# Loading x and the constants in parts, with another order of the engines' work, in an eight-core macaron network

**Profile.** The page is one execution under the profiler, slowest core; times in us unless marked ns, Lnnn a source line. Parts: engine busy times, 40 slices in busy tenths (PEclk is TensorE's granted clock), DMA queues, the critical chain, the costliest instruction groups (busy, mean ns, idle before and its releaser), DMA issues.

```text
span 291.7 us, 4365 instructions; the slowest of 8 cores (288.9 to 291.7 us)
## 1 busy us (share of the span) xinstructions
PE 242.8 (83%) x1328; PEld 193.7 (66%) x1328; DVE 186.6 (64%) x490; ACT 146.6 (50%) x297; POOL 138.2 (47%) x123
## 2 busy tenths in 40 slices
PE   0578979796475867799998999997799999899995
PEld 0558868573131424684754899996698998698994
DVE  1646466448989978879996644465568583766222
ACT  1464635684446883557842535351853346514430
POOL 1132854829813767128850156362435626540751
PEclk9995999877958585579999999999699999999999
DMA  4855831015333541513200000000000000000000
GB/s 102 279 134 130 254 105 37 6 71 181 73 108 73 148 109 60 120 57 88 78 0 0 1 2 0 2 1 0 2 0 0 3 0 4 0 0 2 0 20 18
DMA packets 9351, 16.55 MB, mean 57 GB/s; under 512 B 1256, under 2 KB 2544, under 8 KB 9200
## 3 DMA queue, kind: packets, MB, share of 16 engines
q1 hardware_dynamic: 9328, 16.27, 20.6%
HBM read 15.94 MB, written 0.33 MB: 56 GB/s over the span
## 4 chain that ended last, share of the span: by engine, by line
PE 59%; DVE 16%; ACT 8%; issue 8%; DMA 6%; POOL 2%; SPq 0%; ACTq 0%; DVEq 0%; POOLq 0%
PE y L730 15%; PE flow L659 11%; PE flow L660 9%; PE flow L661 9%; DVE decay L1126 5%; PE m_c L779 3%; PE misc L708 3%; DMA bc_sb<-bc_dram 3%; DMA stage<-split_dram 2%; DVE scan L1133 2%; ACT spread_w L859 2%; ACT decay L942 2%; PE misc L659 1%; PE misc L661 1%; PE misc L660 1%
## 5 line engine op out<-in xcount | busy, mean ns | idle before, releaser
L1211 POOL TENSOR_TENSOR val<-val,spread_w 128x512 f32<-128x512 f32 x56 | 72.2, 1300 | 77.7 <-ACT spread_w L859 53.3
L659 PE MATMUL flow<-xt_hi,w_hi 128*128 128x256 f32 x240 | 81.0, 337 | 3.9 <-DVE w_lo L971 1.5
L661 PE MATMUL flow<-xt_hi,w_lo 128*128 128x256 f32 x240 | 71.7, 299 | 0.0
L660 PE MATMUL flow<-xt_lo,w_hi 128*128 128x256 f32 x240 | 71.6, 298 | 0.0
L1054 DVE TENSOR_TENSOR val<-val,flow 128x512 f32<-128x512 f32 x56 | 38.1, 685 | 44.1 <-POOL val L1211 25.0
L730 PE MATMUL y<-val,w_down 128*128 128x256 f32 x240 | 62.7, 391 | 2.3 <-DVE val L1054 2.2
L659 PEld LDWEIGHTS flow<-xt_hi,w_hi 128*128 128x128 f32 x240 | 50.0, 208 | 7.3 <-DVE xt_lo L994 1.9
L1220 POOL TENSOR_TENSOR scan<-dtu,bc_sb 128x512 f32<-128x512 f32 x32 | 39.9, 1269 | 23.3 <-PE m_c L779 11.8
L660 PEld LDWEIGHTS flow<-xt_lo,w_hi 128*128 128x128 f32 x240 | 49.9, 208 | 0.7 <-issue 0.2
L661 PEld LDWEIGHTS flow<-xt_hi,w_lo 128*128 128x128 f32 x240 | 49.7, 207 | 0.0
L730 PEld LDWEIGHTS y<-val,w_down 128*128 128x128 f32 x240 | 43.0, 194 | 10.1 <-DVE val L1054 3.2
(11 more groups left out here) (147 smaller groups left out, 279.2 us busy)
## 6 DMA issues: line engine op xcount, KB each, us to landing
bc_sb<-bc_dram SPq DMA_DIRECT2D x32, 256.0 KB, 3.4
stage<-split_dram SPq DMA_DIRECT2D x15, 256.0 KB, 5.5
w_down<-down_dram SPq DMA_DIRECT2D x1, 1152.0 KB, 9.6
w_down<-down_dram SPq DMA_DIRECT2D x1, 768.0 KB, 8.8
sel<-sel_dram SPq DMA_DIRECT2D x1, 288.0 KB, 7.8
stage<-split_dram SPq DMA_DIRECT2D x1, 264.0 KB, 7.3
const<-const_dram SPq DMA_DIRECT2D x1, 260.0 KB, 4.3
proj<-proj_dram SPq DMA_DIRECT2D x1, 257.5 KB, 6.2
```

Source lines behind the costliest of these rows:

```text
L659: nc.tensor.matmul(out, w[0], xs[0], start=True, stop=False)
L660: nc.tensor.matmul(out, w[0], xs[1], start=False, stop=False)
L661: return nc.tensor.matmul(out, w[1], xs[0], start=False, stop=True)
L1211: tt(v, v, spread_of(s), ALU.mult).then_inc(cb_pool, 1)
```

**Timings so far.**

| what | before |
|---|---|
| device time, median of 3 runs | 293.28 us (293.15 to 293.28) |
| profiled execution: its own time | 293.51 us |
| profiled execution: span of its slowest core | 291.7 us (8 cores: 288.9 to 291.7) |
| PE busy, weight loads | 242.8 us (83%), 193.7 us (66%) |
| DVE, ACT, POOL busy | 186.6 us (64%), 146.6 us (50%), 138.2 us (47%) |
| chain that ended last, by engine | PE 59%, DVE 16%, ACT 8%, issue 8%, DMA 6%, POOL 2% |
| mean granted clock of the slowest core | 0.900 |

**Reference program.**

```python
def _layernorm(x): return (x - mean(x)) / sqrt(var(x) + 1e-5)

# moe0: 8 experts, top 2, hidden 192      moe1: 8 experts, top 2, hidden 256, and a shared expert
def moe(xf):
    w, idx = top_k(xf @ Wr, 2); w = softmax(w)
    comb = sum(w * one_hot(idx, 8))
    y = einsum('neh,ehc->nec', silu(xf @ W1[e]) * (xf @ W3[e]), W2)
    return einsum('nec,ne->nc', y, comb)          # moe1 adds the shared expert

# mamba: in-projection, 4-tap convolution, silu, projections to dt, B and C, then for each token t
#     h = h * exp(dt_t * A) + dt_t * B_t * u_t;   y_t = sum(h * C_t)      (16 states, 256 channels)
# attn1: q, k, v projected, taken to the spectrum and normed; cumulative sum of k*v over t, unbound by q

x = x + 0.5 * moe0(_layernorm(x))
x = x + mamba(_layernorm(x))
x = x + 0.5 * moe0(_layernorm(x))
x = x + 0.5 * moe1(_layernorm(x))
x = x + attn1(_layernorm(x))
x = x + 0.5 * moe1(_layernorm(x))                 # x: (8, 512, 128) float32
```

**Modification.** x comes in two transfers, one for each span, with a semaphore each. Of the constants only the identity and the iota row (136 of 520 columns) come at the start, the other 384 columns with the attention's weights later. Chunk 0 stands behind the first half of x and the small part of the constants, and the second half of x behind chunk 0. The copy of the identity on VectorE moves behind the first `ln_b`. The numbers in `PLAN` are others throughout; the diff shows the chains of the first stage, of which the first values of `pairs` are the pairs 0 to 3.

```diff
 PLAN = {
-    "prep0": (0, 1, 3, 5, 6, 9, 12, 20, 16, 22, 26, 27),
-    "prep1": (4, 8, 28, 49, 53, 55, 84, 93, 89, 98, 111, 113),
+    "prep0": (0, 1, 2, 7, 8, 10, 11, 18, 14, 20, 30, 32),
+    "prep1": (5, 9, 16, 21, 24, 27, 42, 76, 47, 95, 113, 115),
...
-    "split": (10, 2, 7, 15, 11, 13, 29, 17, 25, 44, 23, 41, 48, 42, 45, 56, 43, 51, 61, 50, 57, 76, 66, 70,
+    "split": (6, 3, 4, 17, 13, 15, 31, 23, 29, 48, 28, 44, 57, 43, 52, 66, 53, 60, 72, 59, 68, 79, 70, 74, 99,
...
-    "pairs": (14, 21, 33, 19, 38, 62, 18, 30, 37, 24, 47, 63, 35, 54, 59, 60, 64, 68, 46, 58, 75, 73, 80, 88,
+    "pairs": (12, 19, 37, 25, 41, 46, 22, 26, 40, 35, 56, 64, 33, 45, 54, 61, 65, 71, 50, 62, 78, 75, 84, 90,
...
@@ the constants
-        ident, tri, idft, ones = (const[:, j * P:(j + 1) * P] for j in range(4))
-        iota = const[:, 4 * P:4 * P + EXPERTS]
+        ident, iota = const[:, 0:P], const[:, P:P + EXPERTS]
+        tri, idft, ones = (const[:, P + EXPERTS + j * P:P + EXPERTS + (j + 1) * P] for j in range(3))
@@ x_wait
-                dve.wait_ge(x_loaded, 16)
+                dve.wait_ge(x_loaded[s.span], 16)
@@ SyncE
-            sp.dma_start(x[:, :, :], x_dram.rearrange("(t p) d -> p t d", p=P)).then_inc(x_loaded, 16)
-            sp.dma_start(const[:, :], const_dram).then_inc(const_loaded, 16)
+            def load_x(span):
+                at = SPAN_STARTS[span]
+                sp.dma_start(x_of[span], x_dram[at:at + W].rearrange("(t p) d -> p t d", p=P)) \
+                    .then_inc(x_loaded[span], 16)
+
+            load_x(0)
+            sp.dma_start(const[:, 0:P + EXPERTS], const_dram[:, 0:P + EXPERTS]).then_inc(const_loaded, 16)
             load_chunk(0)
+            load_x(1)
             sp.dma_start(router_bias[:, 1, :], bias_dram.partition_broadcast(P)).then_inc(bias_loaded, 16)
             sp.dma_start(sel[:, :], sel_dram).then_inc(sel_loaded, 16)
...
                     if s.t == 4:
                         sp.dma_start(proj[:, :], proj_dram).then_inc(proj_loaded, 16)
+                        sp.dma_start(const[:, P + EXPERTS:], const_dram[:, P + EXPERTS:]) \
+                            .then_inc(attn_loaded, 16)
@@ VectorE
             nc.vector.memset(router_bias[:, 0, :], 0.0)
-            dve.wait_ge(const_loaded, 16)
-            nc.vector.tensor_copy(ident_bf[:, :], ident)
...
                     ins.then_inc(ln_xn, 1)
+                    if s.no == 0:
+                        dve.wait_ge(const_loaded, 16)
+                        nc.vector.tensor_copy(ident_bf[:, :], ident)
```

More of the change, by code:

```diff
@@ L65 @@
 PLAN = {
[29 rows of a table removed]
-    "split": (10, 2, 7, 15, 11, 13, 29, 17, 25, 44, 23, 41, 48, 42, 45, 56, 43, 51, 61, 50, 57, 76, 66, 70,
[L96 to L99, removed]
[6 rows of a table removed]
-    "pairs": (14, 21, 33, 19, 38, 62, 18, 30, 37, 24, 47, 63, 35, 54, 59, 60, 64, 68, 46, 58, 75, 73, 80, 88,
[21 rows of a table removed]
[29 rows of a table added]
+    "split": (6, 3, 4, 17, 13, 15, 31, 23, 29, 48, 28, 44, 57, 43, 52, 66, 53, 60, 72, 59, 68, 79, 70, 74, 99,
+        86, 93, 103, 91, 98, 116, 106, 111, 137, 130, 134, 136, 176, 193, 236, 208, 240, 274,
+        277),
+    "setup": (163, 479, 484, 486, 494, 497),
+    "spread": (34, 36, 38, 39, 49, 51, 55, 63, 69, 73, 80, 82, 117, 119, 122, 124, 139, 141, 148, 149, 152,
[6 rows of a table added]
+    "pairs": (12, 19, 37, 25, 41, 46, 22, 26, 40, 35, 56, 64, 33, 45, 54, 61, 65, 71, 50, 62, 78, 75, 84, 90,
[21 rows of a table added]
 }
@@ L536, in macaron_kernel @@
         names = (
-            "x_loaded const_loaded bias_loaded sel_loaded proj_loaded small_loaded down0_loaded down1_loaded out_stored hi_done lo_dve lo_pool "
+            "const_loaded attn_loaded bias_loaded sel_loaded proj_loaded small_loaded down0_loaded down1_loaded out_stored hi_done lo_dve lo_pool "
             "h_full g_full silu_done act_done down_done y_copied cb_dve cb_pool "
@@ L547, in macaron_kernel @@
         sem = {name: ctx.enter_context(nc.semaphore(name)) for name in names}
-        (x_loaded, const_loaded, bias_loaded, sel_loaded, proj_loaded, small_loaded, down0_loaded, down1_loaded, out_stored, hi_done, lo_dve, lo_pool,
+        (const_loaded, attn_loaded, bias_loaded, sel_loaded, proj_loaded, small_loaded, down0_loaded, down1_loaded, out_stored, hi_done, lo_dve, lo_pool,
          h_full, g_full, silu_done, act_done, down_done, y_copied, cb_dve, cb_pool,
@@ L558, in macaron_kernel @@
         bc_loaded = [ctx.enter_context(nc.semaphore(f"bc_loaded{j}")) for j in range(BC_RING)]
+        x_loaded = [ctx.enter_context(nc.semaphore(f"x_loaded{j}")) for j in range(SPANS)]
         w_loaded = [ctx.enter_context(nc.semaphore(f"w_loaded{j}")) for j in range(STAGES)]
@@ L811, in _ @@
                     pe.wait_ge(kv_ready, s.span + 1)
+                    if s.span == 0:
+                        pe.wait_ge(attn_loaded, 16)
                     pe.wait_ge(misc_free, s.misc)
@@ L1066, in _ @@
                     dve.wait_ge(proj_loaded, 16)
+                    dve.wait_ge(attn_loaded, 16)
                     for j in range(3):
@@ L1277, in arrange @@
                                 axis=1))
-    const = np.concatenate([np.eye(P), np.triu(np.ones((P, P))), idft, np.ones((P, P)),
-                            np.tile(np.arange(EXPERTS), (P, 1))], axis=1).astype(np.float32)
+    const = np.concatenate([np.eye(P), np.tile(np.arange(EXPERTS), (P, 1)),
+                            np.triu(np.ones((P, P))), idft, np.ones((P, P))], axis=1).astype(np.float32)
     sel = np.zeros((PARTS * 32, EXPERTS + len(MIXED), P))
```

**Effect.** New time over old: 0.9842, so faster.

| | before | after |
|---|---|---|
| device time, median | 293.21 us (292.12 to 293.28, 4 runs) | 288.68 us (287.60 to 288.98, 4 runs) |
| ratio of times, 95% interval | | 0.9842 (0.9801 to 0.9883) |
| profiled execution: span of the slowest core | 291.7 us | 287.1 us |
| the same: median of the eight cores | 290.4 us | 283.4 us |
| PE busy, slowest core | 242.8 us | 233.6 us |

A forecast was written before the change was run, and what follows sets the result against it. The prediction took loads alone to bound the start, and VectorE, then TensorE, the later stages. A first router matmul 1.5 to 2.5 us earlier, mostly passed on, gave 293.3 - 2.0 = 291.3 us; it predicted 291.2, between 289.0 and 292.8.

The forecast's parts named there:

- 320 KB less ahead of chunk 0 are worth 2.0 to 4.3 us: At the start: 128 KB of x and 68 KB of constants instead of 256 and 260 land chunk 0 2.0 to 4.3 us earlier.
- The statistics of span 1 between chunk 0's low part and xt's take back about 1 us: First stage, VectorE: the norm's statistics of span 1 wait for x's second half behind chunk 0, costing about 1 us.
- The first router matmul comes 1.5 to 2.5 us earlier: TensorE's start, at 10.90 us before: net of the earlier loads and the statistics' cost, 1.5 to 2.5 us earlier.
- the 2.0 us that the forecast took off the time: Whole kernel: the earlier start, mostly passed on by later stages, takes 293.3 us to 291.3 us.
- the norm's earlier start: First norm on VectorE: no longer waiting for all constants, it gains about as much as the 2.0 to 4.3 us.
- The later stages are bound by engines from which the change takes no work, and pass on most of the shift: Scans (VectorE busy 67.34 of 75 us) and afterwards (TensorE 89.22 of 95): work unchanged, most of 1.5 to 2.5 us kept.
- the reorder of these stages only as a way to lose: Rival, scans or expert stages: renumbered orders add some 3 us of new waits, giving 294.3 us; chance of slower 0.12.

The follow-up runs named there:

- run 172: Not a follow-up run: the words say that up to 43 us cores 0 and 6 had each executed 172 matmuls in the profile after.

**Why the prediction had the right sign and the wrong reason.**

**The main cause.** The gain comes from the new order of the engines' work, and most of it from the order of the middle, which is the scans of span 1 with a part of the scans ahead of them and the expert call behind them, not from the earlier loads. With the order alone and the loads of before the kernel took 288.95 us (ratio 0.9846); with the loads alone 294.86 us (ratio 1.0051); with the order of the middle alone, numbers 248 to 598 of the plan, 290.06 us (ratio 0.9874). The kernel before took 293.61 us beside them, so the middle gave 3.6 of the 4.7 us of the whole order.

**What the middle order does.** Two things, about equal in size. Its early half (numbers 248 to 439, ratio 0.9946 alone) raises TensorE's clock in the expert call behind the first scans of span 1. Between 119 and 127 us the granted clock was 0.50 to 0.79 on all eight cores, so TensorE spent some or all of this time at 1.2 GHz instead of 2.4; with this half it was 1.00 on all eight. From the first scan of span 1 to the sum of that call the median core needs 41.4 us instead of 43.9. That the clock is worth most of this is shown by cores that had it without the early half: with the loads alone the one core at 1.00 needed 42.1 us for the same stretch, the other seven 43.2 to 44.1.

What brings the clock up stays open. The half puts a state sum of the scans on TensorE ahead of the call's first pair and lets the norm's low part come sooner, so that TensorE's wait for it falls from 1.47 to 0.64 us on core 0. But the length of this wait alone does not decide: with the late half alone six cores waited 1.47 us, and then the clock between 119 and 127 us was 0.97 to 1.00 on three of them and 0.50 to 0.59 on the other three. Nor did the wait always bring the clock down: on core 2 of the kernel before it stood at 0.50 from 110.4 to 127.5 us, from before the wait to well behind it.

The late half (numbers 440 to 598, ratio 0.9954 alone) puts the last scan of span 1 ahead of a sum from TensorE and of the norm behind it, and the mamba's output earlier on TensorE. The mamba's sum then comes 57.4 - 53.1 = 4.3 us sooner after the first scan of its span, and TensorE idles for 0.5 us instead of 1.9 before the next call's sum. Up to the eighth of the twelve updates of x 2.3 of the 4.3 us are left (114.4 instead of 116.7).

The Trainium skill, "PSUM — Partial Sum Buffer", section "Engine vs sequencer instructions", says that VectorE's queue is strictly first in, first out. The trace agrees: the last scan began at 154.18 us, behind the sum at 151.34, and with the two exchanged at 152.63 us, ahead of it.

**"320 KB less ahead of chunk 0 are worth 2.0 to 4.3 us": the term was mis-sized.** Chunk 0 was split at 8.40 us instead of 9.04 on the slowest cores, 8.25 instead of 8.80 on the median cores, so they were worth some 0.6 us. The landing times of two transfers were taken for a rate, 260 KB in 1.6 to 3.5 us. They were not one: 264 KB of chunk 0 took 6.7 us from issue to landing with 196 KB ahead, 7.3 us with 516 KB ahead.

The Trainium skill, "SBUF — State Buffer", section "The DMA setup-cost knee (why "@ 1 MiB" ≠ asymptote)", fits a transfer by 2 us and 436 GB/s; by that slope an estimate for 320 KB is 0.75 us, near the 0.64 measured, though the cores of one execution differ by more than that. Taken as one transfer the whole 460 KB would by the same fit, an estimate again, land in 3.1 us; in the trace chunk 0 landed 6.7 us after its own issue, so the fit's sum does not hold for these transfers.

**"The statistics of span 1 between chunk 0's low part and xt's take back about 1 us": right.** They took 0.87 us, 9.70 to 10.57 us.

**"The first router matmul comes 1.5 to 2.5 us earlier": wrong.** (The bounds of 2.0 and 4.3 us less 1 us would even have been 1.0 to 3.3.) It came at 11.13 us instead of 10.90, so the 2.0 us that the forecast took off the time were not there. The smaller gain of the load and the 0.87 us were all that stood against each other; the norm's earlier start (3.34 us instead of 5.71) was worth nothing, since xt waited for ScalarE and VectorE to split the chunk.

**"The later stages are bound by engines from which the change takes no work, and pass on most of the shift": the step that failed most.** As no earlier start came, whether they would pass one on is not shown. What failed is that the busy shares of the scans and of the expert stages were read as fixed work. But TensorE's busy time was partly work at the lower clock, and VectorE's order held one engine's result behind another's. In the 75 us around the scans 209 matmuls ran in 55.00 us where 197 had taken 59.00, at a granted clock of 0.89 instead of 0.77. The prediction left the reorder of these stages only as a way to lose; it was the way to win.

**The time.** 291.2 us was forecast with a low end of 289.0; 288.68 us came. The direction was right by luck: the cause that was named gave nothing by itself.

**What is smaller or open.** On the median core the gain was 7.0 us (290.4 to 283.4 in the profiled executions), on the slowest, which sets the time, 4.6. Part of the gain is lost in that difference: with the order of the first stage alone the median core gained 0.8 us, the slowest core stood 3.3 us above it instead of 2.0, and the device time did not move (ratio 1.0026, 0.9998 to 1.0055). The profile after shows one way in which a core falls behind: the stretch of 43 to 51 us on cores 0 and 6.

```profile
43.00:51.00 8.00, 6.19 (x42) 5.32 (x43) 6.03 (x13) 4.73 (x9) 4.85 (x4) 1.00 0.17 34
...
43.00:51.00 8.00, 6.79 (x26) 5.65 (x25) 5.54 (x11) 3.21 (x6) 3.60 (x3) 0.57 0.12 34
```

Core 6 has a granted clock of 0.57 there and gets 26 matmuls done where core 0 gets 42; it ends at 287.1 us, core 0 at 283.2. Both had the same program. Up to 43 us each had run 172 matmuls, and all of core 6's delay is there at its first scan, at 68.6 us against 63.9; a store of 32 KB that the scans need goes out at 57.9 us against 54.9, and lands after 3.2 us against 1.6. The order of the last stages was not run alone; by difference 0.9846 against 0.9874 and 1.0026 leaves it and the first stage about 0.3% together, and the intervals of the two kernels (0.9822 to 0.9869, 0.9857 to 0.9890) overlap. That the loads add something to the new order is not shown either: 0.9842 with them, 0.9846 without. Why the loads alone are slower by 0.5% is not settled: the wait for the second half of x reached 3.64 us on its slowest core, but on the median core its spans were those of before (289.9 us over its runs against 289.8). Here, too, the loss is in the slowest core, 3.1 us above the median core instead of 2.0.

**What to carry to other kernels.**

Where the order of all engines changes, look first at the stages in which two engines are nearly full: what an in-order engine does there ahead of another's input, and at which clock TensorE's busy time was spent, decide more than a start that is half a microsecond earlier. A busy time at half clock is not fixed work; read matmuls per microsecond beside the granted clock. And on several cores ask what the change does to the slowest: an order that helps the median core can leave more to chance on one of the eight.

**What the runs showed of the hardware.**

- One wait of TensorE does not settle its clock: with the late half alone six cores waited 1.47 us ahead of the same matmul, and between 119 and 127 us three of them had a granted clock of 0.97 to 1.00, three 0.50 to 0.59.
- The same program on eight cores splits by the clock: with the late half alone, from the first scan of span 1 to the end of the eighth update of x, the cores at 0.97 to 1.00 between 119 and 127 us needed 113.0 to 113.1 us, those at 0.50 to 0.79 114.3 to 114.7.
- Issue order is not landing order with a fixed distance: the second half of x, 128 KB issued 0.46 us behind chunk 0, let VectorE start at 9.46 us, when ScalarE had already taken the chunk at 8.48 (core 3, loads alone).
